# Choice and placing of rows in parts of two operations, one part per quarter batch, in a fused attention and mixture-of-experts kernel

## Chip, cores and metric

One NeuronCore of a Trainium2 chip. The metric is the device time of one execution in microseconds (us). PE is TensorE, DVE is VectorE, ACT is ScalarE, POOL is GpSimd and SP is SyncE, which issues most transfers.

## What is computed

A layer with 16 batches of 128 tokens of width 128. First comes attention with 16 heads whose scores pass a 3 x 3 convolution, with taps computed from a context; then a mixture of 32 experts, two per token, with a limit of 154 rows (CAP) per expert. What matters here, cut from the reference:

```python
x = x + tanh(g_xattn[0]) * xattn(layernorm(x), ctx_1024, ...)
x = x + tanh(g_ffn[0]) * ffn(layernorm(x), ...)
...
logits = xt @ gate_w + gate_b
top_w, top_i = top_k(softmax(logits), 2)
...
pos_all = cumsum(one_hot(flat_e, E), axis=0) - 1
pos = take_along_axis(pos_all, flat_e[:, None], axis=1)[:, 0]
valid = pos < C
xe = zeros((E, C, D)).at[flat_e, pos_d].add(x_rep, mode='drop')
he = gelu(einsum('ecd,edf->ecf', xe, w1) + b1)
ye = einsum('ecf,efd->ecd', he, w2) + b2
...
y = (y_flat.reshape(T, K, D) * w[..., None]).sum(axis=1)
```

So each token's two experts have to be chosen, its place among that expert's rows found by counting the tokens ahead of it, and its row sent there, before that expert can run.

## The kernel before

After a context stage, a loop written out by hand runs over quarter batches: step (b, hg) is quarter hg (four heads) of batch b, and `run_causal` goes through 16 x 4 of them and 28 more that finish what lags behind. Every engine has a function `step` whose order is its instruction order; semaphores connect the engines.

In one quarter, PE computes scores (lines 1236 and 1237), transposes the exponentials of two quarters ago (1243) and multiplies those of three quarters ago with the values (1256). DVE takes the score maximum (956) and joins it with the one of the band (959), and ACT takes the exponentials (722). In quarters 0 to 2 DVE prepares the taps of batch b+2 (920, 922). In quarter 3, PE transposes the sums of batch b-1 (1286) once ACT has copied them (741, which stands on ACT behind the exponentials of quarter 2 and line 704), and DVE normalises them (971 to 978). POOL forms the products of batch b+1 for the band (588, 592), which PE takes in quarter 2 of batch b (1224), and the tail sums of batch b-1 (613 to 617).

The rows that the experts need follow with a lag. Batch b-3 gets its sum with x and its statistics (946, 493, 498) on DVE, its deviation (468, 470) on POOL, and is normalised on DVE (502). POOL copies it (474), PE transposes it, ACT copies the transpose (737), and the logits follow (1182, 510). Batches are handled in groups, GROUPS: two of four batches, then four of two. For a group, `choose` on DVE picks the first (k = 0) and the second expert (k = 1) in some six operations each; the counts of tokens per expert go on from batch to batch (`add_counts` on POOL, or on DVE for groups from batch LONG on); PE sums them (`places`, into bank 0); `place` turns them into row addresses in six operations on DVE; and `scatter_rows` on POOL sends each batch's two sets of rows by an indirect transfer (481). CHOICE, PLACE and SCATTER are the tables that put these into steps. A whole half of a choice stands in quarter 1 of a batch and a whole placing in quarter 2 or 3. On DVE they come last in their step, so ahead of the next quarter's maximum.

POOL's step, all in quarter 0: counts, products, tail sums, the deviation of batch b-3, the copy of batch b-4, the bias of batch b-1 (583), then the row transfers of SCATTER[b].

When all transfers have landed, SP loads ten tiles of rows (438). PE transposes each into a bank (1304, called in `slots`), DVE copies it (1136) and its addresses (1137), and 32 experts follow, with two groups of matmuls each (1417, 1425). All tiles use bank 6, so one transpose waits for the copy of the one before it; the first expert's matmul stands on PE behind the first four.

Of the kernel before, what the change touches and what calls it, by code (L numbers as in the profile page):

```python
# [10 lines left out]
ALU = mybir.AluOpType  # L11
ACT = mybir.ActivationFunctionType
AX = mybir.AxisListType
# [73 lines left out]
def program(nc, a, out, xs_d, ys_d, kern_d, kd, qd):  # L87
    ctx = ExitStack()
    with ctx:
# [421 lines left out]

        def choose(dve, g, k):

            n, w = GROUPS[g]
            these = slice(n, n + w)
            lgs = lg[:, n % 8:n % 8 + w, :]
            wide = [128, w, E]
            levels = down[:].rearrange("p (o e) -> p o e", o=1).broadcast_to(wide)
            links = [LINKS[g] + k * (5 if w == 4 else 4)]
# [6 lines left out]
            if k:  # L526
                link(dve.scalar_tensor_tensor(lgs, oh[:, 0, these, :], -BIG, lgs, ALU.mult, ALU.add))
            else:
                dve.wait_ge(s["c_lgsb"], n + w)
            link(dve.tensor_reduce(top[:, k, these], lgs, AX.X, ALU.max))  # L530
            if w == 4:
                link(dve.tensor_tensor(rank[:], lgs, top[:, k, these].rearrange("p (b o) -> p b o", o=1).broadcast_to(wide), ALU.is_ge))
                link(dve.tensor_tensor(rank[:], rank[:], levels, ALU.mult))
            else:
                for u in range(w):
                    ins = dve.scalar_tensor_tensor(rank[:, u, :], lg[:, n % 8 + u, :], top[:, k, n + u:n + u + 1], down[:], ALU.is_ge, ALU.mult)
                link(ins)
            link(dve.tensor_reduce(left[:, k, these], rank[:, 0:w, :], AX.X, ALU.max))
            chosen = dve.tensor_tensor(oh[:, k, these, :], levels, left[:, k, these].rearrange("p (b o) -> p b o", o=1).broadcast_to(wide),
                                       ALU.is_equal)  # L540
            if k == 0:
                link(chosen)
                return
            chosen.then_inc(s["c_chosen"], 1)
            dve.wait_ge(s["c_chosen"], g + 1)
            dve.tensor_tensor(cnt[:, these, :], oh[:, 0, these, :], oh[:, 1, these, :], ALU.add).then_inc(s["c_cnt"], 1)
            if n >= LONG:
# [5 lines left out]
        def place(dve, g):  # L553

            n, w = GROUPS[g]
            these = slice(n, n + w)
            links = [g * 5]

            def link(ins):
                ins.then_inc(s["c_pos"], 1)  # L560
                links[0] = links[0] + 1
                dve.wait_ge(s["c_pos"], links[0])

            dve.wait_ge(s["c_posps"], g + 1)
            before_them = bank[0][:, 0:w * E].rearrange("p (o b e) -> p o b e", o=1, e=E).broadcast_to([128, 2, w, E])
            link(dve.tensor_tensor(r1[:, :, 0:w, :], oh[:, :, these, :], before_them, ALU.mult))
            link(dve.tensor_reduce(pos[:, :, these], r1[:, :, 0:w, :], AX.X, ALU.add))
            link(dve.tensor_tensor(q1[:, :, these], pos[:, :, these], code[:, :, these], ALU.subtract))
            link(dve.scalar_tensor_tensor(q1[:, :, these], left[:, :, these], -float(STRIDE), q1[:, :, these], ALU.mult, ALU.add))
            link(dve.scalar_tensor_tensor(q1[:, :, these], pos[:, :, these], float(CAP), q1[:, :, these], ALU.is_lt, ALU.mult))  # L570
            dve.scalar_tensor_tensor(qi[:, :, these], code[:, :, these], float(E * STRIDE), q1[:, :, these], ALU.add,  # L571
                                     ALU.add).then_inc(s["c_place"], 1)

# [11 lines left out]
        def pool_causal(pool):  # L585
# [265 lines left out]
        def dve_any(dve):  # L851
# [43 lines left out]
            for i in range(B // 2):  # L895
# [5 lines left out]
                for g, (n, w) in enumerate(GROUPS):  # L901
                    if n + w == i * 2 + 2:
                        for k in range(2):
                            choose(dve, g, k)
            for g in range(len(GROUPS)):
                place(dve, g)

        def dve_causal(dve):
# [30 lines left out]
            def step(c, b, hg, u):  # L939
# [44 lines left out]
                for g in range(len(GROUPS)):  # L984
                    for k in range(2):
                        if hg == 1 and CHOICE[g][k] == b:
                            choose(dve, g, k)
                    if PLACE[g] == (b, hg):
                        place(dve, g)

# [3 lines left out]
        def _(dve):  # L994
# [158 lines left out]
            for j in range(NEED[2]):  # L1153
                slots(0, j)
            run_experts(dve, turn)
# [61 lines left out]
        def pe_causal(pe):  # L1217
# [13 lines left out]
            def step(c, b, hg, u):  # L1231
# [42 lines left out]
                for g in range(len(GROUPS)):  # L1274
                    if PLACE[g] == (b, hg + 1):
                        if there(b - 2, B):
                            pe.wait_ge(s["c_o"], b - 1)
                        places(pe, g)
                if hg == 3 and there(b - 1, B):
                    pe.wait_ge(s["c_o4sb"], b)  # L1280
                    wait(pe, s["c_o"], b - 1)
                    for g in range(len(GROUPS)):
                        if PLACE[g][0] == b:
                            pe.wait_ge(s["c_pos"], g * 5 + 1)
                    for g in range(HG):
# [16 lines left out]
        def _(pe):  # L1302
# [142 lines left out]
            for j in range(NEED[2]):  # L1445
                slots(0, j)
            first(0, 0, 0)
# [61 lines left out]
```

## Time and profile before

| | us |
|---|---|
| median of 3 runs | 392.06 (391.56 to 395.09) |
| profiled execution | 392.22 |
| its span, first to last instruction | 390.4 |
| PE busy | 308.2 (79%) |
| DVE busy | 256.2 (66%) |
| ACT busy | 213.3 (55%) |
| POOL busy | 174.4 (45%) |

The mean granted clock of TensorE is 0.892 of full speed. Busy shares are means over stages with different limits: context stage, loop over batches, the stretch in which the last rows are chosen and sent, experts, output. Times in the rows are us from the span's start.

### The profile page before, as it was taken

What the parts mean: (1) busy time and instruction counts of PE and PEld (TensorE: products, weight loads), DVE (VectorE), ACT (ScalarE), POOL (GpSimd) and SP (SyncE); (2) the same over time, 40 slices, a digit from 0 to 9 for tenths busy, and PEclk for the clock granted to TensorE, in tenths of its full rate; (3) what the DMA queues carried; (4) which work ended last, traced back from release to release, by engine and by line L of the source; (5) the groups of instructions that cost most, each with busy time, mean ns of one, the idle gap of its engine ahead of it and who ended that gap; (6) DMA issues with size and microseconds to landing.
All of it is one profiled execution on the core that took longest, in us unless ns stands there. A gap on an engine that the chain in (4) does not pass through costs nothing.

```text
span 390.4 us, 7845 instructions
## 1 busy us (share of the span) xinstructions
PE 308.2 (79%) x2169; PEld 226.1 (58%) x2169; DVE 256.2 (66%) x946; ACT 213.3 (55%) x672; POOL 174.4 (45%) x331
## 2 busy tenths in 40 slices
PE   2749889799999999897988879952119999999900
PEld 1528646565656666465655556531009999999900
DVE  0999755677778888966989767775512444444337
ACT  1048664588878888755876658730014555555500
POOL 4025500534345555523586464776630555544520
PEclk9969896999999999988999889975558999999965
DMA  7897864365543212112221220111124989894137
GB/s 210 202 321 255 277 243 122 112 193 170 168 130 88 62 50 64 32 40 64 63 56 41 67 74 9 34 30 35 36 77 108 314 261 315 272 317 141 42 122 221
DMA packets 61542, 53.09 MB, mean 136 GB/s; under 512 B 8159, under 2 KB 50063, under 8 KB 61327
## 3 DMA queue, kind: packets, MB, share of 16 engines
q1 hardware_dynamic: 56814, 46.70, 39.7%
q0 software_dynamic: 2304, 4.74, 3.6%
q10 hardware_dynamic: 2384, 1.18, 1.1%
q8 instruction: 17, 0.28, 0.3%
q14 instruction: 23, 0.19, 0.2%
HBM read 34.63 MB, written 16.81 MB: 132 GB/s over the span
## 4 chain that ended last, share of the span: by engine, by line
PE 51%; DVE 16%; ACT 9%; POOL 7%; DMA 7%; issue 6%; SPq 2%; DVEq 0%; ACTq 0%; POOLq 0%
PE bank L1425 9%; PE bank L1417 9%; PE bank L1237 8%; PE bank L1304 5%; POOL xs_d L481 4%; DVE room L956 4%; ACT p L722 3%; PE bank L1256 3%; PE bank L1236 2%; PE bank L1243 2%; PE bank L1327 2%; ACT room L704 2%; PE bank L1345 2%; PE bank L1286 2%; DMA histb<-in_histb 2%
## 5 line engine op out<-in xcount | busy, mean ns | idle before, releaser
L722 ACT ACTIVATE p<-bank,room 128x128 f32<-128x128 f32 x256 | 73.1, 371 | 16.0 <-DVE room L959 14.6
L1237 PE MATMUL bank<-eh_all,pre 128*128 128x512 f32 x128 | 67.8, 613 | 0.0
L837 ACT ACTIVATE room<-bank,b 128x154 f32<-128x154 f32 x128 | 39.3, 390 | 43.5 <-PE bank L1417 43.5
L693 POOL DMA_INDIRECT ys_d<-eh_all,dest x40 | 38.3, 957 | 49.4 <-DVE eh_all L1142 48.8
L956 DVE TENSOR_REDUCE room<-bank 128x4 f32<-128x512 f32 x64 | 44.1, 689 | 16.6 <-PE bank L1237 16.1
L716 ACT ACTIVATE pT<-bank 128x512 f32<-128x512 f32 x64 | 38.3, 599 | 29.4 <-PE bank L1243 28.2
L1243 PEld LDWEIGHTS bank<-ident,p 128*128 128x128 f32 x256 | 32.3, 142 | 34.5 <-issue 31.8
L1417 PE MATMUL bank<-room,w1r 128*128 128x154 f32 (+1 forms) x256 | 40.0, 300 | 0.0
L1425 PE MATMUL bank<-room,w2r 128*128 128x154 f32 x256 | 39.0, 295 | 0.1
L1243 PE MATMUL bank<-ident,p 128*128 128x128 f32 x256 | 38.6, 273 | 0.0
L1417 PEld LDWEIGHTS bank<-room,w1r 128*128 128x128 f32 x256 | 35.9, 195 | 0.1
L1256 PE MATMUL bank<-pT,vflat 128*32 128x128 f32 x512 | 27.4, 286 | 10.7 <-ACT room L741 10.1
L1425 PEld LDWEIGHTS bank<-room,w2r 128*128 128x128 f32 x256 | 34.9, 190 | 0.3 <-issue 0.3
L613 POOL TENSOR_TENSOR room<-vflat,room 128x128 f32<-128x128 f32 x16 | 6.5, 406 | 59.7 <-ACT room L726 59.7
L1146 DVE TENSOR_SCALAR eh_all<-bank,b 128x154 f32<-128x154 f32 x32 | 12.1, 378 | 26.1 <-PE bank L1425 26.1
L1237 PEld LDWEIGHTS bank<-eh_all,pre 128*128 128x128 f32 x128 | 25.6, 200 | 2.6 <-issue 0.3
L1236 PE MATMUL bank<-near_b,ident_b 128*128 128x512 bf16 x64 | 25.4, 397 | 1.5 <-ACT p L722 1.1
L592 POOL TENSOR_TENSOR pre<-room,pre 128x128 f32<-128x128 f32 (+1 forms) x64 | 26.0, 436 | 0.0
L1256 PEld LDWEIGHTS bank<-pT,vflat 128*32 128x32 f32 x512 | 10.1, 108 | 22.4 <-ACT room L741 14.3
L588 POOL TENSOR_TENSOR room<-headmask,room 128x320 f32<-128x320 f32 x16 | 12.2, 760 | 23.7 <-ACT pre L789 13.4
L481 POOL DMA_INDIRECT xs_d<-xn,qi x16 | 16.4, 1026 | 13.3 <-DVE qi L571 7.5
L650 POOL COPY eh_all<-room 128x256 f32 x16 | 8.9, 587 | 28.2 <-ACT room L763 28.1
(211 smaller groups left out, 627.7 us busy)
## 6 DMA issues: line engine op xcount, KB each, us to landing
w1r<-in_w SPq DMA_DIRECT2D x32, 256.0 KB, 4.3
w2r<-in_w SPq DMA_DIRECT2D x32, 256.0 KB, 3.8
kd<-pre SPq DMA_DIRECT2D x12, 256.0 KB, 3.5
eh_all<-kd SPq DMA_DIRECT2D x64, 48.0 KB
pre<-qd SPq DMA_DIRECT2D x64, 48.0 KB
xs_d<-in_c_bg SPq DMA_DIRECT2D x1, 2580.0 KB, 11.2
x<-xs_d SPq DMA_DIRECT2D x40, 64.5 KB, 2.6
ys_d<-zeros SPq DMA_DIRECT2D x8, 256.0 KB, 3.1
```

Source lines behind the costliest of these rows:

```text
L481: pool.indirect_dma_start(xs_d, bass.IndirectOffsetOnAxis(ap=qi[:, k, m:m + 1], axis=0), rows[:, m, :], None).then_inc(s["st_xs"], 16)
L693: pool.indirect_dma_start(ys_d, bass.IndirectOffsetOnAxis(ap=dest[:, g:g + 1], axis=0), yrow[g % RING], None).then_inc(st_ys[g % RING], 16)
L716: act.activation(pT[hg % 2][:].rearrange("p h t -> p (h t)"), bank[4 + hg % 2][:], ACT.Copy).then_inc(s["c_pT"], 1)
L722: ins = act.activation(p[hg % 2][:, hh, :], bank[2 + hg % 2][:, hh * T:(hh + 1) * T], ACT.Exp, bias=nm[u][:, h:h + 1])
L837: ins = act.activation(he[u % 2][:, c, :], bank[2 * (u % 2) + c // 2][:, (c % 2) * CAP:(c % 2 + 1) * CAP], ACT.Gelu, bias=b1[:, e, c:c + 1])
L956: dve.tensor_reduce(nraw[:, hs], bank[2 + hg % 2][:].rearrange("p (h t) -> p h t", h=GHEADS), AX.X, ALU.max, negate=True).then_inc(s["dve_ ...
L1236: pe.matmul(bank[2 + hg % 2][:], ident_b[:], near_b[:].rearrange("p h t -> p (h t)"), start=True, stop=False)
L1237: pe.matmul(bank[2 + hg % 2][:], qs[u][:, hg, :], kbd[u][:, :, hg, :], start=False, stop=True).then_inc(s["c_conv"], 1)
L1243: ins = pe.transpose(bank[4 + hg % 2][:, hh * T:(hh + 1) * T], p[hg % 2][:, hh, :], ident[:])
L1256: ins = pe.matmul(bank[6][32 * hh:32 * hh + 32, g * T:(g + 1) * T], vflat[:, first:first + 32], pT[g % 2][:, hh, :], start=True, stop=True)
L1417: ins = pe.matmul(bank[2 * (u % 2) + c // 2][:, (c % 2) * CAP:(c % 2 + 1) * CAP], w1r[:, u, c * 128:c * 128 + 128], xeT[:, bass.ds(e * STR ...
L1425: ins = pe.matmul(bank[4 + u % 2][:, 0:CAP], w2r[:, u, c, :], he[u % 2][:, c, :], start=c == 0, stop=c == FC - 1)
```

## The change

Both halves of a choice become six parts of about two operations, `choose(dve, g, part)`, and a placing three parts of two, `place(dve, g, part)`. The tables CHOOSE_AT and PLACE_AT put parts into steps (b, hg). For the two groups of four batches a choice is spread over six quarters with one part each (of batches 8 and 9, and of 12 and 13), and a placing over three (from quarter 2 of batch 10, and of batch 14). Later groups have parts in ones, threes or sixes. The masking of the first expert moves from the second half into the first. A wait for the operation before now stands at the head of an operation rather than behind the one it waits for. SCATTER moves each row's transfers about a batch later. LONG goes from 12 to 8, so DVE counts all groups of two batches, and POOL those of four at the start of steps 10 and 14. The first four tiles of experts are transposed into banks 4 to 7.

```diff
-CHOICE = [(8, 9), (12, 13), (14, 15), (16, 16), (18, 18), (20, 20)]
-PLACE = [(10, 2), (14, 2), (16, 2), (17, 2), (18, 3), (20, 3)]
-SCATTER = {10: (0,), 11: (1,), 12: (2,), 13: (3,), 14: (4, 5), 15: (6, 7), 16: (8, 9), 17: (10, 11), 19: (12, 13), 21: (14, 15)}
+CHOOSE_AT = {(8, 1): (0, (0,)), (8, 2): (0, (1,)), (8, 3): (0, (2,)), (9, 0): (0, (3,)), (9, 1): (0, (4,)), (9, 2): (0, (5,)),
+             (12, 1): (1, (0,)), (12, 2): (1, (1,)), (12, 3): (1, (2,)), (13, 0): (1, (3,)), (13, 1): (1, (4,)), (13, 2): (1, (5,)),
+             (14, 3): (2, (0,)), (15, 0): (2, (1,)), (15, 1): (2, (2,)), (15, 2): (2, (3,)), (15, 3): (2, (4,)), (16, 0): (2, (5,)),
+             (16, 3): (3, (0, 1, 2)), (17, 0): (3, (3, 4, 5)), (18, 1): (4, (0, 1, 2)), (18, 2): (4, (3, 4, 5)),
+             (20, 1): (5, (0, 1, 2, 3, 4, 5))}
+PLACE_AT = {(10, 2): (0, (0,)), (10, 3): (0, (1,)), (11, 0): (0, (2,)), (14, 2): (1, (0,)), (14, 3): (1, (1,)), (15, 0): (1, (2,)),
+            (16, 2): (2, (0, 1, 2)), (17, 2): (3, (0, 1, 2)), (18, 3): (4, (0, 1, 2)), (20, 3): (5, (0, 1, 2))}
+COUNTS = {10: 0, 14: 1}
+SCATTER = {11: (0,), 12: (1,), 13: (2,), 14: (3,), 15: (4, 5), 16: (6, 7), 17: (8,), 18: (9, 10, 11), 19: (12, 13), 21: (14, 15)}
...
-LONG = 12
+LONG = 8
...
+FIRST_BANKS = [4, 5, 6, 7]
...
-        def choose(dve, g, k):
+        def choose(dve, g, part):
...
             def link(ins):
                 ins.then_inc(s["c_route"], 1)
                 links[0] = links[0] + 1
-                dve.wait_ge(s["c_route"], links[0])
...
+            if part in (0, 3):
+                after()
+                link(dve.tensor_reduce(top[:, k, these], lgs, AX.X, ALU.max))
+                if w == 4:
+                    after()
+                    link(dve.tensor_tensor(rank[:], lgs, top[:, k, these].rearrange("p (b o) -> p b o", o=1).broadcast_to(wide), ALU.is_ge))
+            elif part in (1, 4):
+                after()
+                if w == 4:
+                    link(dve.tensor_tensor(rank[:], rank[:], levels, ALU.mult))
...
+                after()
+                link(dve.tensor_reduce(left[:, k, these], rank[:, 0:w, :], AX.X, ALU.max))
...
+                if k == 0:
+                    link(chosen)
+                    after()
+                    link(dve.scalar_tensor_tensor(lgs, oh[:, 0, these, :], -BIG, lgs, ALU.mult, ALU.add))
+                    return
...
-                for g, (n, w) in enumerate(GROUPS):
-                    if n < LONG and PLACE[g][0] == b:
-                        for m in range(n, n + w):
-                            add_counts(pool, m)
+                if b in COUNTS:
+                    n, w = GROUPS[COUNTS[b]]
+                    for m in range(n, n + w):
+                        add_counts(pool, m)
...
+                if (b, hg) in CHOOSE_AT:
+                    g, parts = CHOOSE_AT[b, hg]
+                    for part in parts:
+                        choose(dve, g, part)
+                if (b, hg) in PLACE_AT:
+                    g, parts = PLACE_AT[b, hg]
+                    for part in parts:
+                        place(dve, g, part)
...
             for j in range(NEED[2]):
-                slots(0, j)
+                dve.wait_ge(s["xeT_ps"], j + 1)
+                dve.tensor_copy(xeT[:, j * 128:(j + 1) * 128], bank[FIRST_BANKS[j]][:, 0:128]).then_inc(s["xeT_sb"], 1)
+                dve.tensor_copy(dest[:, j:j + 1], xg[:, j, D:]).then_inc(s["dest_ready"], 1)
...
+            def first_slots(j):
+                pe.wait_ge(ld_xg[j], 16)
+                transpose(bank[FIRST_BANKS[j]][:, 0:128], xg[:, j, 0:D]).then_inc(s["xeT_ps"], 1)
...
             for j in range(NEED[2]):
-                slots(0, j)
+                first_slots(j)
```

## Rows read from the trace of the kernel before

**Rows 1.** The page's chain that ended last, shares of the span by engine.

```profile
PE 51%; DVE 16%; ACT 9%; POOL 7%; DMA 7%; issue 6%; SPq 2%; DVEq 0%; ACTq 0%; POOLq 0%
```

**Rows 2.** Stretches from:to, batches 7 to 13: length, busy per engine (instructions), clock, transfers.

```profile
core 0: us, PE busy (x) PEld busy (x) DVE busy (x) ACT busy (x) POOL busy (x), PEclk, DMA share, GB/s
145.62:155.97 10.35, 10.25 (x82) 6.48 (x81) 9.12 (x31) 8.59 (x29) 5.26 (x13) 1.00 0.22 62
155.97:169.76 13.79, 11.90 (x82) 7.64 (x81) 10.40 (x36) 8.57 (x29) 5.24 (x13) 0.88 0.18 53
169.76:183.73 13.97, 11.85 (x82) 7.71 (x81) 10.32 (x37) 8.57 (x29) 6.37 (x17) 0.88 0.15 45
183.73:194.19 10.46, 10.36 (x84) 6.58 (x83) 9.64 (x36) 8.67 (x29) 4.05 (x9) 1.00 0.15 42
194.19:207.02 12.83, 11.34 (x94) 7.13 (x93) 11.74 (x32) 9.14 (x30) 10.46 (x21) 1.00 0.29 79
207.02:220.61 13.59, 11.03 (x70) 6.70 (x69) 11.22 (x36) 7.97 (x28) 7.28 (x15) 0.87 0.20 56
220.61:234.70 14.09, 11.96 (x82) 7.78 (x81) 9.96 (x37) 8.56 (x29) 8.24 (x19) 0.88 0.18 51
```

**Rows 3.** Timeline of DVE in batch 6; in brackets the idle time before, and its releaser.

```profile
137.25 0.69 DVE L956 TENSOR_REDUCE room<-bank 128x4 f32<-128x512 f32 x1 [0.27 <-PE bank L1237]
...
142.41 0.69 DVE L956 TENSOR_REDUCE room<-bank 128x4 f32<-128x512 f32 x1 [0.22 <-PE bank L1237]
...
143.35 0.35 DVE L964 TENSOR_TENSOR room<-room 128x32 f32<-128x32 f32 x1
...
144.18 0.17 DVE L971 TENSOR_TENSOR rsum<-bank,room 128x16 f32<-128x16 f32 x1 [0.48 <-PE bank L1286]
```

**Rows 4.** Timeline of PE: its waits in batches 8, 11 and 12.

```profile
165.38 0.43 PE L1256 MATMUL bank<-pT,vflat 128*32 128x128 f32 x8 [1.89 <-ACT room L741]
...
200.59 1.10 PE L1224 MATMUL bank<-pre,room 128*96 128x130 f32 x8 [1.44 <-ACT xcT L737]
...
216.28 0.43 PE L1256 MATMUL bank<-pT,vflat 128*32 128x128 f32 x8 [2.32 <-ACT room L741]
```

**Rows 5.** Stretches: both halves of group 0's choice, and its placing; columns as above.

```profile
160.08:161.96 1.88, 1.88 (x22) 1.50 (x21) 1.71 (x7) 1.05 (x4) 1.40 (x4) 1.00 0.00 0
173.87:175.99 2.12, 2.12 (x23) 1.71 (x22) 1.91 (x9) 1.05 (x4) 1.49 (x4) 1.00 0.00 0
190.18:191.76 1.58, 1.48 (x14) 0.66 (x12) 1.41 (x8) 1.53 (x5) 0.00 (x0) 1.00 0.44 124
```

**Rows 6.** Timeline of batch 11 and the start of batch 12, DVE and POOL.

```profile
195.30 2.41 DVE L920 TENSOR_SCALAR room<-room,taps 128x128 f32<-128x128 f32 x3
...
204.21 1.54 DVE L964 TENSOR_TENSOR room<-room 128x32 f32<-128x32 f32 x1
...
204.74 1.65 POOL L592 TENSOR_TENSOR pre<-room,pre 128x128 f32<-128x128 f32 x4
...
207.81 0.68 DVE L920 TENSOR_SCALAR pre<-room,taps 128x128 f32<-128x128 f32 x3
```

**Rows 7.** Stretches after the loop: all engines, then POOL alone three times, then DVE alone.

```profile
255.51:287.00 31.49, 7.16 (x46) 5.08 (x38) 16.92 (x86) 4.09 (x10) 21.65 (x35) 0.54 0.11 36
...
256.11:259.07 2.96, 2.80 (x9) 0.84 0.05 14
260.36:265.22 4.86, 3.94 (x4) 0.50 0.13 41
265.84:266.93 1.09, 1.01 (x4) 0.50 0.11 34
...
255.36:261.81 6.45, 5.74 (x28) 0.71 0.05 12
```

**Rows 8.** Loads of expert tiles (KB each, us to landing), their issues, the first expert's matmuls.

```profile
x<-xs_d SPq DMA_DIRECT2D x10, 64.5 KB, 1.9
...
288.34 4.63 SPq L438 DMA_DIRECT2D x<-xs_d  x10
...
293.18 2.37 PE L1417 MATMUL bank<-room,w1r 128*128 128x154 f32 x8
```

More of the change, by code:

```diff
@@ L518, in choose, with after @@
             levels = down[:].rearrange("p (o e) -> p o e", o=1).broadcast_to(wide)
-            links = [LINKS[g] + k * (5 if w == 4 else 4)]
+            k = part // 3
+            links = [LINKS[g] + ((0, 2, 4, 6, 8, 10) if w == 4 else (0, 1, 3, 5, 6, 8))[part]]
+            def after():
+                wait(dve, s["c_route"], links[0])
             def link(ins):
@@ L523, in link @@
                 links[0] = links[0] + 1
-                dve.wait_ge(s["c_route"], links[0])
-            if k:
-                link(dve.scalar_tensor_tensor(lgs, oh[:, 0, these, :], -BIG, lgs, ALU.mult, ALU.add))
-            else:
[L529 to L546, printed above, removed]
@@ L547, in choose @@
-            if n >= LONG:
+            if part == 0:
+                dve.wait_ge(s["c_lgsb"], n + w)
+            if part in (0, 3):
[8 more added lines that the diff above has]
+                    link(dve.tensor_tensor(rank[:], rank[:], levels, ALU.mult))
+                else:
+                    for u in range(w):
+                        ins = dve.scalar_tensor_tensor(rank[:, u, :], lg[:, n % 8 + u, :], top[:, k, n + u:n + u + 1], down[:], ALU.is_ge, ALU.mult)
+                    link(ins)
+                after()
+                link(dve.tensor_reduce(left[:, k, these], rank[:, 0:w, :], AX.X, ALU.max))
+            else:
+                after()
+                chosen = dve.tensor_tensor(oh[:, k, these, :], levels, left[:, k, these].rearrange("p (b o) -> p b o", o=1).broadcast_to(wide),
+                                           ALU.is_equal)
+                if k == 0:
+                    link(chosen)
+                    after()
+                    link(dve.scalar_tensor_tensor(lgs, oh[:, 0, these, :], -BIG, lgs, ALU.mult, ALU.add))
+                    return
+                chosen.then_inc(s["c_chosen"], 1)
+                dve.wait_ge(s["c_chosen"], g + 1)
+                dve.tensor_tensor(cnt[:, these, :], oh[:, 0, these, :], oh[:, 1, these, :], ALU.add).then_inc(s["c_cnt"], 1)
@@ L548, in choose @@
+            if n >= LONG and part == 5:
                 dve.wait_ge(s["c_cnt"], g + 1)
@@ L551, in choose, with place, after @@
                     dve.tensor_tensor(csum[:, m + 1, :], csum[:, m, :], cnt[:, m, :], ALU.add).then_inc(s["c_csum"], 1)
-        def place(dve, g):
+        def place(dve, g, part):
             n, w = GROUPS[g]
             these = slice(n, n + w)
-            links = [g * 5]
+            links = [g * 5 + 2 * part]
+            def after():
+                wait(dve, s["c_pos"], links[0])
             def link(ins):
@@ L561, in link @@
                 links[0] = links[0] + 1
[L562 to L572, printed above, removed]
+            if part == 0:
+                dve.wait_ge(s["c_posps"], g + 1)
+                before_them = bank[0][:, 0:w * E].rearrange("p (o b e) -> p o b e", o=1, e=E).broadcast_to([128, 2, w, E])
+                after()
+                link(dve.tensor_tensor(r1[:, :, 0:w, :], oh[:, :, these, :], before_them, ALU.mult))
+                after()
+                link(dve.tensor_reduce(pos[:, :, these], r1[:, :, 0:w, :], AX.X, ALU.add))
+            elif part == 1:
+                after()
+                link(dve.tensor_tensor(q1[:, :, these], pos[:, :, these], code[:, :, these], ALU.subtract))
+                after()
+                link(dve.scalar_tensor_tensor(q1[:, :, these], left[:, :, these], -float(STRIDE), q1[:, :, these], ALU.mult, ALU.add))
+            else:
+                after()
+                link(dve.scalar_tensor_tensor(q1[:, :, these], pos[:, :, these], float(CAP), q1[:, :, these], ALU.is_lt, ALU.mult))
+                after()
+                dve.scalar_tensor_tensor(qi[:, :, these], code[:, :, these], float(E * STRIDE), q1[:, :, these], ALU.add,
+                                         ALU.add).then_inc(s["c_place"], 1)
         def places(pe, g):
@@ L902, in dve_any @@
                     if n + w == i * 2 + 2:
-                        for k in range(2):
-                            choose(dve, g, k)
+                        for part in range(6):
+                            choose(dve, g, part)
             for g in range(len(GROUPS)):
-                place(dve, g)
+                for part in range(3):
+                    place(dve, g, part)
         def dve_causal(dve):
@@ L983, in step @@
                     stage(dve, b - 3, 1 - u)
[L984 to L989, printed above, removed]
+                if (b, hg) in CHOOSE_AT:
+                    g, parts = CHOOSE_AT[b, hg]
+                    for part in parts:
+                        choose(dve, g, part)
+                if (b, hg) in PLACE_AT:
+                    g, parts = PLACE_AT[b, hg]
+                    for part in parts:
+                        place(dve, g, part)
             run_causal(dve, step)
@@ L1273, in step @@
                     transpose_rows(pe, b - 4, u)
[L1274 to L1278, printed above, removed]
+                if PLACE_AT.get((b, hg + 1), (0, (1,)))[1][0] == 0:
+                    if there(b - 2, B):
+                        pe.wait_ge(s["c_o"], b - 1)
+                    places(pe, PLACE_AT[b, hg + 1][0])
                 if hg == 3 and there(b - 1, B):
@@ L1281, in step @@
                     wait(pe, s["c_o"], b - 1)
-                    for g in range(len(GROUPS)):
-                        if PLACE[g][0] == b:
-                            pe.wait_ge(s["c_pos"], g * 5 + 1)
+                    if (b, 2) in PLACE_AT:
+                        pe.wait_ge(s["c_pos"], PLACE_AT[b, 2][0] * 5 + 1)
                     for g in range(HG):
```

## The prediction

> **What bounds the kernel now.** I began with the chain of work that ended last [rows 1]: TensorE (PE) holds half of it, VectorE (DVE) 16%. That is a mean over stages, so I next cut the attention loop into batches, from one first score maximum (line 956) to the next [rows 2]. The reader should see two kinds of batch. Batch 7 takes 10.35 us with PE busy for 10.25: PE sets the pace. Batches 8, 9, 12 and 13 take 13.79, 13.97, 13.59 and 14.09. These are the four that hold half a choice of a group of four batches, and their granted clock is 0.87 or 0.88 instead of 1.00. Batch 11 takes 12.83 at full clock, and batch 10, which holds a whole placing, only 10.46.
>
> The PE rows with their idle time show the way it happens [rows 4]. The choice stands on DVE ahead of the next maximum; ScalarE's exp waits for that maximum; the copy of line 741 stands behind the exp; PE's line 1256 waits for the copy, 1.89 us in batch 8 and 2.32 in batch 12, and something between in the other two. Behind each of the four the granted clock goes from 2.4 to 1.2 GHz for a while, which is what the 0.87 and 0.88 are; behind the wait of 1.44 in batch 11 it does not. So batch 8 loses 13.79 - 10.35 = 3.44: 1.89 of waiting and 1.55 of slow clock.
>
> DVE itself has little room. In an undisturbed batch it idles 0.27 us before the maximum of quarter 1, 0.22 before that of quarter 3 and 0.48 before line 971 [rows 3], and not at all before that of quarter 2: 0.97 in all.
>
> Behind the loop lies a stretch of 31.49 us [rows 7] with PE at 7.16 busy and POOL at 21.65: POOL's row transfers, with waits of POOL between them. Then the experts start [rows 8], and they run at PE's pace to the end, so what comes earlier at their first matmul comes earlier at the end.
>
> **Part 1: choice in parts.** Nothing is removed: the halves of a choice take 1.88 and 2.12 us on DVE [rows 5], and the same twelve operations come back as six parts of 4.00 / 6 = 0.67, three per batch. Queued behind each part is the next maximum, hence exp, hence PE. I follow one pair of batches (8, 9):
> - Batch 8, quarter 1: no idle there, so 0.67 goes through exp and line 741 to PE.
> - Quarter 2: 0.67, against the 0.22 and 0.48 of idle time behind it: covered.
> - Quarter 3: 0.67, behind line 978, so it delays the next batch's maximum.
> - Batch 9, quarter 0: 0.67 less 0.27. Quarter 1: 0.67, no cover. Quarter 2: covered as above.
>
> The parts on the path sum to 0.67 + 0.67 + 0.40 + 0.67 = 2.41 a pair. If that idle time isn't there when it is wanted, the cost is the whole 4.00. PE meets the 2.41 in three pieces, one in batch 8 and two in batch 9 (ahead of lines 1224 and 1256), the longest near 1 us, below the 1.44 after which the clock stayed up. So I book no clock loss: 20.70 + 2.41 = 23.1 a pair, against 27.76 (batches 8 and 9) and 27.68 (12 and 13).
>
> **What the parts run into.** POOL's products (line 588, and 1.65 us of line 592 [rows 6]) take 2.4 us in every batch, in quarters 2 and 3 where nothing holds them up. DVE operations that read SBUF stretch beside them: the three of line 920 from 0.68 to 2.41, line 964 from 0.35 in a calm batch [rows 3] to 1.54. One meeting is therefore worth 0 to 1.73. Batch 11 shows both at once, and its 2.48 over batch 7 is their sum: 1.73, and 1.19 of which the 0.48 of idle time behind covers a part, leaving 0.75. In batches 8 and 9 the parts of quarter 2 come up against the products: 0.7 for the pair, nearer to 0, since a part can also wait while DVE would have idled. In 12 and 13 a row transfer precedes the products and shifts them by its 2.4 us onto line 964, twice, with the cover mostly used up: 1.9 for the pair, between 2 x 0.75 and 2 x 1.19. So 23.8 and 25.0: gains of 3.9 and 2.7.
>
> **Part 2: placing in parts, and transfers one batch later.** A placing of four batches is 1.58 us [rows 5] and cost batch 10 only 0.1, since POOL's products, held behind a transfer, were out of its way. In parts its first pair (0.9) loses about 0.2 in quarter 2, the second (0.4) all of it in quarter 3, the third 0.4 less 0.27 in quarter 0 of batch 11: 0.7. In return POOL no longer waits for the placing at the end of step 10, and its products of that step no longer meet line 920 in batch 11 (the 2.41). But the counts of group 0 now stand until the last part of the choice in batch 9, quarter 2, and push the products behind them toward the start of batch 10: 0.5, between 0 and 1.73. The second meeting of batch 11 stays: 0.75. So batches 10 and 11 become 20.70 + 0.7 + 0.5 + 0.75 = 22.65, against 23.29: gain 0.6. Batch 14 has no taps to compute and swallows its parts. The loop gains 3.9 + 2.7 + 0.6 = 7.2.
>
> SP's queue is passed by nothing, but its query stores wait for DVE's taps and so leave up to 2.4 us later; what they feed is needed a batch later, and if that cover failed it would be those 2.4 us, once a pair.
>
> **Part 3: the tail.** Here the change gives something back. Two rows (four transfers) fewer are sent before 255.51, because every row leaves a batch later. Four transfers with their gaps take 4.86 [rows 7], 1.26 each on POOL's path. Counted from 255.51, POOL then has: tail sums, deviation, copy and bias 2.96; transfers of rows 6 and 7 4.86; deviation and copy 1.09; row 8, two transfers, 2.3; 1.09; rows 9 to 11, 7.4; a copy 0.3; and twice 4.86, with some 0.2 of issue before each group, 1.1: 30.8. Counting moved to DVE saves POOL its four counts. Today's waits of POOL for placings vanish, because all groups are then placed in time. One new wait appears: row_mean of batch 14 now stands on DVE behind both halves of the choice of batches 10 and 11. Today DVE takes 6.45 for that choice, the normalising of batch 13, a placing, the sums of batch 15 and the statistics of batch 14 [rows 7]. In the new order all of it but the row_mean of batch 13 follows that batch's deviation, which ends some 2.2 into POOL's list, and two counts (0.4) are added: row_mean is done at about 9.2. POOL's list reaches its deviation at 2.96 + 0.2 + 4.86 = 8.0, so it waits 1.2, with the semaphores 1.5; bounds 0 and 3. So 32.3 instead of 31.49: a loss of 0.8.
>
> **Part 4: first tiles in four banks.** Today each transpose waits for the copy of the one before it, and the first expert's matmul, behind the fourth, begins at 293.18 [rows 8]. With a bank each they wait only for their loads: ten issues in 4.63 us from 288.34, so the fourth is issued at 289.7 and lands 1.9 later, at 291.6, and with the transpose itself (0.3) the matmul starts at 291.9. Gain 1.3; 0 if the loads land as slowly as the transposes run now, and 1.5 at best.
>
> **Sum.** 7.2 - 0.8 + 1.3 = 7.7. The profiled execution took 392.22 (span 390.4 and 1.8 around it), 0.16 above the median of the runs: 392.2 - 7.7 = 384.5.
>
> **Rivals.**
> - The clock still falls. The waits of a pair follow each other closely and add up to 2.4; if together they bring the clock down, each fall costs 1.55 [rows 2, 4], two to four of them 3 to 6: 387.5 to 390.5. For it: 1.89 sufficed. Against it: 1.44 in one piece did not, and mine are broken up.
> - The parts disappear altogether. DVE was 9.12 of 10.35 busy in batch 7; as the only bound it would need 11.1 in each of four batches and 10.4 in the other two, 65.2 instead of 78.7, and the rest as above: 392.2 - 13.5 + 0.8 - 1.3 = 378.2. Against it: no idle time before the maximum of quarter 2.
> - Slower: the parts meet POOL. At 1.73 a meeting, beyond the ones booked, four to five eat the whole gain and seven make it slower by 1%; of some twenty parts in the loop half lie in quarters 2 and 3, and eight meetings more give 384.5 + 13.8 = 398.3. Against it: maxima read PSUM and stayed at 0.69, and a part of two small operations has fewer chances to wait than three taps. The Trainium skill, in "GPSIMD Engine Reference", section 1 (Specifications), says that GpSimd shares its SBUF interfaces with VectorE and contends with instructions in a two-port mode or with two SBUF inputs; the rows agree for lines 920 and 964, and by that rule the parts' two-input operations are the ones exposed.
> - It does not do what it says: the last two deviations still stand behind transfers (four and two of them), and DVE's order ahead of them costs more than 1.5. At the upper bound, 3 us, and with all choices of the tail as late, the tail loses 3 instead of 0.8: 386.7.
>
> **Chances.** Forecast 0.56, clock 0.17, parts disappear 0.12, slower 0.07, tail 0.08. One per cent, 3.9 us, is about what a measurement of this kernel can tell from no change; the border of faster is 388.1. Forecast, vanishing parts, most of the tail case and a third of the clock case lie below it: 0.80; 0.14 within; 0.06 slower. The range runs from 380.0, between forecast and vanishing parts, to 390.5, most of the clock case.
>
> **What would show it.** In the profile after: batches 8 and 9, 12 and 13 near 11.5 to 12.5 with the clock at 1.00; no PE wait of 1.8 or more; batch 11 without the 2.41 of line 920; POOL's stretch after the loop at 32 us with no wait for line 571 but one for line 498; first expert matmul 1.3 earlier against the end of the row transfers. It is wrong if the clock row still dips in the choice batches, or if DVE's operations in the parts run well over 0.4 each.

## The result, and the profile after

The changed kernel takes 378.62 us (median of 4 runs, 377.86 to 380.64) against 391.81 beside it, a ratio of 0.9653 [0.9589, 0.9717]. The forecast was 384.5 with a range of 380.0 to 390.5: the sign is right, the gain some 1.7 times what was booked, and the time lies below the range. The profiled execution took 378.72, its span is 376.9, its mean granted clock 0.906. Executions of one kernel fall into a fast and a slow state; ratios are of fast ones, and the only trace of a slow one below is that of the run with whole halves (394.45, against a median of 388.71). The start of batch 0 moves by up to 4 us between the traces of this document (75.1 to 79.0), whose context stage is the same, so stretches from batch 8 on are compared below, not spans.

Stretches of the changed kernel, as in [rows 2, 7]: batches 8 to 13 by the first score maximum (now line 987), from the last row transfer of step 15 to the end of the last of all, and from there to the first expert's matmul.

```profile
core 0: us, PE busy (x) PEld busy (x) DVE busy (x) ACT busy (x) POOL busy (x), PEclk, DMA share, GB/s
155.89:167.08 11.19, 10.64 (x87) 6.75 (x90) 10.48 (x38) 8.71 (x30) 5.20 (x13) 1.00 0.19 58
167.08:177.83 10.75, 9.82 (x78) 6.22 (x77) 9.35 (x37) 8.46 (x29) 5.86 (x17) 1.00 0.18 55
177.83:188.50 10.67, 10.35 (x84) 6.70 (x84) 9.80 (x36) 8.71 (x29) 5.40 (x14) 1.00 0.18 52
188.50:199.09 10.59, 10.43 (x86) 6.61 (x88) 9.48 (x33) 8.72 (x30) 7.35 (x15) 1.00 0.27 77
199.09:210.90 11.81, 10.82 (x88) 6.88 (x86) 11.46 (x38) 9.24 (x30) 7.66 (x16) 1.00 0.24 69
210.90:222.01 11.11, 9.54 (x74) 5.93 (x77) 9.84 (x37) 7.87 (x28) 7.19 (x17) 1.00 0.21 62
...
242.80:274.41 31.61, 6.52 (x36) 4.77 (x36) 17.95 (x93) 3.27 (x8) 24.73 (x35) 0.53 0.14 44
274.41:279.44 5.03, 1.52 (x4) 0.81 (x5) 0.92 (x6) 0.00 (x0) 0.00 (x1) 0.50 0.35 86
```

Look at the lengths and the clock together. The four choice batches took between 13.59 and 14.09 [rows 2] and now take between 10.75 and 11.81, and none of the six batches has a clock below 1.00. Batches 8 to 13 sum to 66.12 instead of 78.73: 12.6 us, where 7.2 were forecast. The stretch behind the loop is 31.61 (31.49 [rows 7]), and the first expert comes 5.03 behind it. Before, the last transfer ended at 287.00 [rows 7] and the first expert's matmul began at 293.18 [rows 8], 6.18 later: 1.15 gained. DVE's share of the chain that ended last went from 16% [rows 1] to 20%, while PE's stayed at half.

| stretch | before | after | change | forecast |
|---|---|---|---|---|
| batches 8 and 9 | 27.76 | 21.94 | -5.82 | -3.9 |
| batches 10 and 11 | 23.29 | 21.26 | -2.03 | -0.6 |
| batches 12 and 13 | 27.68 | 22.92 | -4.76 | -2.7 |
| behind the loop | 31.49 | 31.61 | +0.12 | +0.8 |
| to the first expert | 6.18 | 5.03 | -1.15 | -1.3 |

The longest waits of PE in batches 8, 9, 12 and 13, as in [rows 4]:

```profile
163.92 0.42 PE L1291 MATMUL bank<-pT,vflat 128*32 128x128 f32 x8 [0.49 <-ACT room L771]
...
175.09 0.43 PE L1291 MATMUL bank<-pT,vflat 128*32 128x128 f32 x8 [0.70 <-ACT room L771]
...
206.93 0.43 PE L1291 MATMUL bank<-pT,vflat 128*32 128x128 f32 x8 [0.78 <-ACT room L771]
...
215.60 1.10 PE L1259 MATMUL bank<-pre,room 128*96 128x130 f32 x8 [0.55 <-ACT xcT L767]
...
218.91 0.43 PE L1291 MATMUL bank<-pT,vflat 128*32 128x128 f32 x8 [0.70 <-ACT room L771]
```

The 1.89 of batch 8 is 0.49, and the 2.32 of batch 12 is 0.78, the longest wait of PE that is left in batches 8 to 13. How a part now stands on DVE (batch 8, then lines of batches 11 and 12):

```profile
157.87 0.69 DVE L987 TENSOR_REDUCE room<-bank 128x4 f32<-128x512 f32 x1 [0.28 <-PE bank L1272]
...
160.01 0.24 DVE L540 TENSOR_REDUCE top<-lg 128x4 f32<-128x128 f32 x1
160.29 0.29 DVE L543 TENSOR_TENSOR rank<-lg,top 128x128 f32<-128x128 f32 x1
160.50 0.68 DVE L987 TENSOR_REDUCE room<-bank 128x4 f32<-128x512 f32 x1
...
162.80 0.48 DVE L509 TENSOR_SCALAR xn<-x,mv,rs 128x128 f32<-128x128 f32 x1
163.20 0.56 DVE L547 TENSOR_TENSOR rank<-rank,down 128x128 f32<-128x128 f32 x1
163.79 0.29 DVE L553 TENSOR_REDUCE left<-rank 128x4 f32<-128x128 f32 x1
163.99 0.68 DVE L987 TENSOR_REDUCE room<-bank 128x4 f32<-128x512 f32 x1
...
165.19 0.17 DVE L1002 TENSOR_TENSOR rsum<-bank,room 128x16 f32<-128x16 f32 x1
...
189.29 0.67 DVE L951 TENSOR_SCALAR room<-room,taps 128x128 f32<-128x128 f32 x3
...
207.57 1.53 DVE L995 TENSOR_TENSOR room<-room 128x32 f32<-128x32 f32 x1
```

The first part occupies 160.01 to 160.50, 0.49, not the booked 0.67: the next maximum starts 0.21 behind the start of the part's last operation, before that one ends. The six parts of batches 8 and 9 take 0.49, 0.79, 0.53, 0.52, 0.49 and 0.46 from their start to that of what follows, 3.28 together instead of 4.00. In quarter 2 the normalising of line 509 takes 0.48. Line 1002 no longer waits 0.48 as line 971 did [rows 3]: the parts fill that idle time. The 2.41 of batch 11 [rows 6] is 0.67; the 1.54 of line 964 stays, as 1.53.

### The profile page after: what moved, and what is told of

Read it like the earlier page. It is cut to its first block, busy times and chain, and to the rows that moved or that the text cites. A ratio compares the mean times of both kernels' runs of the same rounds, so it can differ in the third digit from the quotient of the medians.

```text
span 376.9 us, 7826 instructions
## 1 busy us (share of the span) xinstructions
PE 299.3 (79%) x2148; PEld 221.4 (59%) x2169; DVE 254.6 (68%) x950; ACT 213.6 (57%) x672; POOL 173.7 (46%) x327
## 4 chain that ended last, share of the span: by engine, by line
PE 50%; DVE 20%; ACT 10%; POOL 8%; issue 6%; DMA 5%; DVEq 1%; SPq 0%; ACTq 0%; POOLq 0%
PE bank L1454 9%; PE bank L1462 9%; PE bank L1272 8%; PE bank L1337 5%; DVE room L987 5%; POOL xs_d L488 5%; ACT p L752 4%; PE bank L1291 3%; ACT room L734 3%; PE bank L1278 2%; PE bank L1360 2%; ACT room L771 2%; PE bank L1319 2%; DVE pre L953 2%; DMA histb<-in_histb 2%
## 5 line engine op out<-in xcount | busy, mean ns | idle before, releaser
L1272 PE MATMUL bank<-eh_all,pre 128*128 128x512 f32 x128 | 65.3, 592 | 1.6 <-issue 0.8
L1272 PEld LDWEIGHTS bank<-eh_all,pre 128*128 128x128 f32 x128 | 24.5, 191 | 2.4 <-issue 0.3
L1337 PE MATMUL bank<-ident,x 128*128 128x128 f32 x40 | 11.7, 296 | 13.1 <-DMA x<-xs_d 13.1
L1175 DVE COPY eh_all<-bank 128x128 f32<-128x128 f32 x40 | 11.5, 288 | 14.7 <-PE bank L1337 14.6
```

Of the source, the lines that this page charges most:

```text
L1272: pe.matmul(bank[2 + hg % 2][:], qs[u][:, hg, :], kbd[u][:, :, hg, :], start=False, stop=True).then_inc(s["c_conv"], 1)
L1337: return pe.transpose(dst, src, ident[0:src.shape[0], 0:src.shape[0]])
```

## The experiments

Every ratio is to the kernel before, measured beside the run.

**Where the gain comes from.** Both halves of the choices of batches 0 to 7 whole again, all else as changed:

```diff
-CHOOSE_AT = {(8, 1): (0, (0,)), (8, 2): (0, (1,)), (8, 3): (0, (2,)), (9, 0): (0, (3,)), ...
+CHOOSE_AT = {(8, 1): (0, (0, 1, 2)), (9, 1): (0, (3, 4, 5)), (12, 1): (1, (0, 1, 2)), (13, 1): (1, (3, 4, 5)), ...
```

> The changed kernel with one thing undone: both halves of the choices of the two groups of four batches stand whole again in quarter 1 of batches 8, 9, 12 and 13. Cover theory (a part of two operations disappears in VectorE's idle time, so TensorE hardly waits and keeps its clock): these four batches go back to 13 to 14 us with one TensorE wait of 1.6 or more and a granted clock near 0.88 in each, and the time rises by 9 to 11 us, to 387.5 to 389.5. Rival (the waits were moved, so the same twelve operations are cheaper wherever they stand): a rise of less than 3.

Measured: 388.71, 0.9922 [0.9888, 0.9956]. Batches 8 and 9 are 14.83 and 13.68. Batches 12 and 13, and PE's wait in each:

```profile
209.87:223.73 13.86, 11.37 (x77) 7.14 (x71) 11.37 (x37) 8.60 (x29) 7.67 (x16) 0.88 0.20 58
223.73:237.71 13.98, 11.52 (x80) 7.76 (x81) 9.93 (x36) 8.57 (x29) 8.19 (x19) 0.88 0.18 52
```
```profile
219.35 0.43 PE L1287 MATMUL bank<-pT,vflat 128*32 128x128 f32 x8 [2.44 <-ACT room L767]
...
233.34 0.42 PE L1287 MATMUL bank<-pT,vflat 128*32 128x128 f32 x8 [2.08 <-ACT room L767]
```

The long wait and the slow clock come back together, much as the kernel before had them [rows 2, 4], and with them most of the time: by the ratios, 2.7% of the 3.5% gained. The opposite run, the kernel before with these choices alone in parts:

```diff
-CHOICE = [(8, 9), (12, 13), (14, 15), ...
+CHOOSE_AT = {(8, 1): (0, (0,)), ..., (9, 2): (0, (5,)), (12, 1): (1, (0,)), ..., (13, 2): (1, (5,)), (14, 1): (2, (0, 1, 2)), ...
```

> The kernel before with only the choice of the two groups of four batches in six parts; placings whole and at their old places, row transfers at their old times, counts on POOL, one bank for the tiles. Cover theory: 9.5 to 11.5 us faster than before, 380 to 382, batches 8 and 9 together near 22, batch 11 still near 12.8. Rival (the later row transfers and the split placing carry a good part of the gain): 4 to 7 us faster, as I had booked for batches 8, 9, 12 and 13.

Measured: 381.86, 0.9735 [0.9674, 0.9795]. Batches 8 to 14 are 11.18, 10.76, 10.46, 12.83, 11.81, 11.10 and 10.29: the choice batches are those of the changed kernel, while batch 11 keeps its length and its stretched taps:

```profile
192.94 2.40 DVE L946 TENSOR_SCALAR room<-room,taps 128x128 f32<-128x128 f32 x3
```

So the split of the choice carries 10.6 of the loop's 12.6. The 2.2 of batch 11 come with the later transfers and the placing in parts together; no run takes these two apart. The four banks alone, in the kernel before:

```diff
-                slots(0, j)
+                first_slots(j)
```

> The kernel before with only the first four tiles of experts in four banks. If that part is worth what the two traces say (5.03 instead of 6.18 us from the end of the row transfers to the first expert's matmul): 1.0 to 1.3 us faster than before, 390.5 to 391. Rival (the head start is lost at the slow clock of the first matmuls): within 0.4 of before.

Measured: 391.04, 0.9979 [0.9938, 1.0021], 0.3 below the median of the kernel before: the time tells no change, and doesn't decide between the two expectations. In the trace the first expert comes 5.05 behind the last transfer instead of 6.18. The loop of this kernel is that of the kernel before, and its batch 8 shows something else:

```profile
164.41 0.43 PE L1259 MATMUL bank<-pT,vflat 128*32 128x128 f32 x8 [1.89 <-ACT room L742]
```
```profile
154.99:167.12 12.13, 10.19 (x81) 6.46 (x81) 10.41 (x36) 8.57 (x29) 5.24 (x13) 1.00 0.18 52
167.12:181.14 14.02, 11.86 (x81) 7.46 (x81) 10.32 (x37) 8.57 (x29) 6.37 (x17) 0.88 0.20 52
```

The same wait of 1.89 stands there, and this time the clock stays at 1.00 and the batch takes 12.13 instead of 13.79. So the 1.55 of slow clock that the prediction counts in batch 8 isn't there in every execution.

**What a part costs.** With each wait behind the operation it waits for, as before (the wait at the head of the next stays as well):

```diff
                 ins.then_inc(s["c_route"], 1)
                 links[0] = links[0] + 1
+                dve.wait_ge(s["c_route"], links[0])
```

> The changed kernel with the wait for each linked operation put back directly behind it, so that the next maximum starts only when the part's last operation is through. If my 0.67 for a part was too much because that wait is gone (a part then ends some 0.15 earlier): 1.5 to 2.5 us slower than the changed kernel. If the parts are covered by idle time anyway: slower by less than 0.6.

Measured: 382.45, 0.9757 [0.9701, 0.9812], 3.8 above the 378.62 of the changed kernel and more than either expectation. Batches 8 and 9 are 23.20, and POOL's wait behind the loop is 1.74. But each link is waited for twice here, so another run drops the waits at the head:

```diff
             def after():
-                wait(dve, s["c_route"], links[0])
+                pass
```

> Edit: the changed kernel, with each wait of the parts behind the operation it waits for and none at the head of the next: the run that put waits behind kept the one at the head too, so that each link was waited for twice, which in a part's middle was 0.35 from start to start instead of 0.28. My theory (what shortens a part from 0.67 to 0.49 is that the next maximum no longer waits for the end of the part's last operation): the middle is 0.28 to 0.32 again, the end of a part 0.32 instead of 0.21, so a part is about 0.62, batches 8 and 9 together 22.3 to 22.9 (21.94 changed, 23.20 with two waits), and the time is 380 to 381.5. Rival (the second wait made the difference, and the place of a single wait is worth nothing): batches 8 and 9 at 21.9 to 22.1 and the time within 0.5 of the changed kernel's.

Measured: 381.47, 0.9741 [0.9683, 0.9799], beside the changed kernel itself:

> Edit: none, the changed kernel itself beside the run with single waits. All theories: 378 to 379, batches 8 and 9 together at 21.9.

That gave 378.73, 0.9681 [0.9624, 0.9738], with 21.92 for batches 8 and 9. The intervals overlap; the trace is clearer. Batches 8 and 9 with single waits behind, and the first part there:

```profile
155.61:167.27 11.66, 10.76 (x91) 6.79 (x90) 10.74 (x37) 8.83 (x30) 5.33 (x13) 1.00 0.19 59
167.27:178.56 11.29, 9.85 (x79) 6.31 (x72) 9.60 (x37) 8.35 (x29) 6.16 (x17) 1.00 0.18 52
```
```profile
159.73 0.25 DVE L541 TENSOR_REDUCE top<-lg 128x4 f32<-128x128 f32 x1
160.01 0.29 DVE L544 TENSOR_TENSOR rank<-lg,top 128x128 f32<-128x128 f32 x1
160.34 0.69 DVE L989 TENSOR_REDUCE room<-bank 128x4 f32<-128x512 f32 x1
```

The middle of the part is 0.28 as in the changed kernel; its end is 0.33 instead of 0.21, and the part 0.61. The pair is 22.95, a hair over what my theory expected and far from the rival's 22.1; the place of one wait is worth 1.0 us there. Batches 12 and 13 take 22.94 with it and 22.89 without, but quarter 0 of batch 14, from maximum to maximum, then takes 1.98 instead of 1.59: a delay at the end of batch 13 is made up there, so 0.4 of the cost lies behind the cut. The Trainium skill, "VectorE: DVE Perf Modes", section "The DRAIN you can't avoid", reports that a semaphore after each of eight copies cost nothing over one after the last. Between the two operations of a part a wait stands in both versions, so these rows don't test it there; behind the last one, where an operation that needs nothing of it is next, they show a cost of 0.12.

**Is DVE the bound?** One more operation in each part, 0.25 to 0.29 long:

```diff
+                dve.tensor_reduce(q2[:, 1, these], lgs, AX.X, ALU.max)
```

> The changed kernel with one more operation ahead of each of the twelve parts in batches 8, 9, 12 and 13: a maximum over the logits into a place that nobody reads, 0.25 to 0.3 us, 1.7 us of VectorE work a pair. If VectorE is now the bound of these batches, each pair grows by 1.4 to 1.7. If idle time still covers the parts, by less than 0.7. My own price (nothing covered in quarters 1 and 3) says 1.1.

Measured: 381.65, 0.9758 [0.9681, 0.9834]. Batches 8 and 9 grow by 1.29 to 23.23, 12 and 13 by 0.50, and quarter 0 of batch 14 by another 0.40. The first figure lies between the 1.1 and the 1.4 that were expected. But from its start to that of the next an added operation takes 0.17 to 0.20, not its length, so the six of a pair add 1.10: in the first pair all of it reaches the end, and DVE's order is the bound there. In the second a fifth or so is covered.

**How long may a piece be?** The same choice in four pieces instead of six:

```diff
-(8, 1): (0, (0,)), (8, 2): (0, (1,)), (8, 3): (0, (2,)), (9, 0): (0, (3,)), (9, 1): (0, (4,)), (9, 2): (0, (5,)), ...
+(8, 1): (0, (0, 1)), (8, 3): (0, (2,)), (9, 1): (0, (3, 4)), (9, 2): (0, (5,)), ...
```

> The changed kernel with the first four operations of each half of a choice of groups 0 and 1 in one piece in quarter 1 (about 1.1 us) and the last two where they are or one quarter on. If the clock is what makes long pieces dear (a TensorE wait of 1.44 kept it up, 1.89 did not): the single waits come to 1.0 to 1.4, the clock stays at 1.00, and the four batches cost 0 to 1.5 more in all. Rival (waits that follow each other add up for the clock): the clock falls in two or more of the four, 3 to 6 us slower than the changed kernel.

Measured: 380.94, 0.9757 [0.9672, 0.9842]. First and last of the four long waits of PE, and the batches they stand in:

```profile
163.97 0.43 PE L1287 MATMUL bank<-pT,vflat 128*32 128x128 f32 x8 [1.14 <-ACT room L767]
...
219.78 0.43 PE L1287 MATMUL bank<-pT,vflat 128*32 128x128 f32 x8 [1.44 <-ACT room L767]
```
```profile
155.29:167.12 11.83, 10.69 (x88) 6.74 (x90) 10.25 (x37) 8.60 (x30) 5.34 (x13) 1.00 0.18 56
...
211.29:222.53 11.24, 9.80 (x79) 6.19 (x72) 9.61 (x38) 8.49 (x29) 7.58 (x18) 1.00 0.20 61
```

Four waits of 1.14 to 1.44 leave the clock at 1.00, in all four batches. These take 1.27 more than in the changed kernel, where the four waits sum to 2.67 and not to 5.40: no more than the waits grew.

**What the transfers cost.** Rows 0 to 2 held until step 14, so that no transfer stands ahead of the products in batches 11 to 13:

```diff
-SCATTER = {11: (0,), 12: (1,), 13: (2,), 14: (3,), ...
+SCATTER = {14: (0, 1, 2, 3), ...
```

> The changed kernel with the row transfers of batches 0 to 2 taken out of steps 11 to 13 and put into step 14, so that GpSimd's products stand at their usual place. I had booked 0.75 for batch 11 and 1.9 for 12 and 13: if that was right, these three batches shrink by 2 to 2.7 in all. If I overbooked, as their lengths suggest (10.59, 11.81, 11.11 against 10.35, 11.19, 10.75 without a transfer): by 1.0 to 1.3. The end comes later by itself, since step 14 then has eight transfers: 5 to 8 us slower as a whole.

Measured: 381.22, 0.9754 [0.968, 0.9828]; in the loop, batches 11 to 13:

```profile
190.36:200.47 10.11, 10.01 (x80) 6.31 (x79) 9.15 (x33) 8.69 (x29) 5.29 (x13) 1.00 0.20 58
200.47:211.65 11.18, 10.69 (x88) 6.75 (x90) 10.47 (x38) 8.69 (x30) 5.19 (x13) 1.00 0.22 59
211.65:222.39 10.74, 9.86 (x79) 6.21 (x77) 9.34 (x37) 8.44 (x29) 5.85 (x17) 1.00 0.19 55
```

They are shorter by 0.48, 0.63 and 0.37, together 1.48 where 2.65 (0.75 and 1.9) had been booked, and batches 12 and 13 now equal 8 and 9. Of the 1.48, 0.37 come back in quarter 0 of batch 14 (1.95 against 1.58). The total is worse all the same, by 2.6 where 5 to 8 were expected: POOL has those transfers to do in step 14, and the last one of all ends 119.70 behind the start of batch 8 against 118.52 in the changed kernel.

**A better version.** A first attempt sent two rows more before the stretch behind the loop, with the choices and placings of later groups moved ahead:

```diff
-PLACE_AT = {..., (14, 2): (1, (0,)), (14, 3): (1, (1,)), (15, 0): (1, (2,)), (16, 2): (2, (0, 1, 2)), ...
+PLACE_AT = {..., (14, 1): (1, (0,)), (14, 2): (1, (1,)), (14, 3): (1, (2,)), (16, 1): (2, (0, 1, 2)), ...
-SCATTER = {..., 13: (2,), 14: (3,), 15: (4, 5), 16: (6, 7), 17: (8,), 18: (9, 10, 11), ...
+SCATTER = {..., 13: (2, 3), 14: (4, 5), 15: (6, 7), 16: (8, 9), 17: (10,), 18: (11,), ...
```

> An attempt at a faster version: the changed kernel with the placing of group 1 in quarters 1 to 3 of batch 14, the choice of group 2 from quarter 0 of batch 14 on, group 2 and 3 placed in quarter 1, and two rows per step sent from step 13 on, so that four transfers fewer are left after the loop; TensorE's wait for the placing is adapted. If the tail is bound by the row transfers, it ends 3 us earlier (28.5 instead of 31.6): 375 to 376.5. If VectorE's chain of the last choices is what counts there: within 1 us of the changed kernel.

Measured: 378.68, 0.9716 [0.9638, 0.9794]: no gain. From the last transfer of step 15 to the last of all it is 27.2 instead of 31.6, but that first transfer itself ends 3.5 later, counted from the start of batch 8 (90.4 against 86.9 in the changed kernel). The row that shows why is one on POOL, whose transfer of step 14 waits for a placing that DVE finishes late, with the tail sums queued behind it:

```profile
234.32 1.07 POOL L483 DMA_INDIRECT xs_d<-xn,qi  x1 [4.80 <-DVE qi L596]
```

Two smaller steps then ran beside the changed kernel. In the first, row_mean of batch 14 goes ahead of half a choice on DVE:

```diff
-(17, 0): (3, (3, 4, 5))
+(17, 1): (3, (3, 4, 5))
```

> Edit: the changed kernel, with the second half of the choice of batches 10 and 11 one quarter later, so that row_mean of batch 14 stands ahead of it on DVE. My reading (POOL's idle time of 0.95 us ahead of the deviation of batch 14 is on the path of the tail): that wait goes, the stretch from the end of the loop's last row transfers to the last transfer of all shrinks from 31.61 to about 30.7, and the time falls by 0.9, to about 377.7. Rival (POOL would wait for something else at once, such as the placing of the next group, which is now later): the stretch stays within 0.3 of 31.6 and the time stays at 378.6.

The second also places batches 4 to 7 a little earlier and sends one row more by the end of the loop:

```diff
-(14, 2): (1, (0,)), (14, 3): (1, (1,)), (15, 0): (1, (2,)),
+(14, 1): (1, (0,)), (14, 2): (1, (1, 2)),
-SCATTER = {..., 14: (3,), 15: (4, 5), 16: (6, 7), 17: (8,), 18: (9, 10, 11), ...
+SCATTER = {..., 14: (3, 4), 15: (5, 6), 16: (7, 8), 17: (9,), 18: (10, 11), ...
```

> Edit: as the run with row_mean first, and the placing of batches 4 to 7 stands in quarters 1 and 2 of batch 14, in two pieces, so that one more row (two transfers) is sent by the end of the loop: rows 3 and 4 in step 14, 5 and 6 in step 15, 7 and 8 in 16, 9 in 17, 10 and 11 in 18. My reading (the tail is POOL's list of transfers, about 1.2 us each): the stretch behind step 15 falls by a further 2.4 or less, DVE's choice taking over as its bound; 1 to 2 of that remain, so 376 to 377.5. Rival (as in the earlier attempt, POOL waits for the placing inside step 14 and holds back the tail sums that batch 14's normalising needs): batch 14 grows by over 1 us and the time is no better than with row_mean first.

> Edit: none, the changed kernel itself, as the measure for the two runs beside it on the same chip. All theories: within 0.5% of 378.6, the stretch behind the loop at 31.6, POOL's wait ahead of the deviation of batch 14 at 0.95.

Measured: changed kernel 378.38, 0.9719 [0.968, 0.9759]; row_mean first 377.27, 0.9677 [0.9646, 0.9708]; both 376.62, 0.9653 [0.9617, 0.9689]. The stretches from the last transfer of step 15 to the last of all are 31.40, 30.73 and 29.36; the last is this row:

```profile
244.24:273.60 29.36, 5.96 (x38) 4.01 (x36) 18.12 (x94) 3.72 (x10) 22.90 (x34) 0.58 0.13 42
```

The best version is 1.8 below the changed kernel in the median, with intervals that just overlap. Its last stretch begins with one row less to send; counted from the start of batch 8, its last transfer ends at 115.85 against 118.19 in the changed kernel beside it, 2.3 earlier.

## Why the prediction was wrong

**The bound, and the way from choice to clock: right in the main.** Whole halves bring back waits of some 2 us and the clock of 0.88; parts take away both. The price of the clock was less certain than booked: the 1.89 of batch 8 cost 1.55 of slow clock in one trace and nothing in another. The likeliest rival, that the clock still falls, did not come: the short waits of a pair left it at 1.00, and so did pieces with waits of up to 1.44.

**The step that failed: the price of a part, "six parts of 4.00 / 6 = 0.67", and the cover it was given.** Without transfers in the way a pair was forecast at 23.1, and took 21.94 and, with the transfers held back, 21.92: 1.2 too much, twice. The average of a whole half holds a wait behind each operation and one operation that takes 0.59 beside one of POOL. In the changed kernel what follows starts before the part's last operation ends, so the six parts take 3.28 and not 4.00. Putting single waits back brings the first pair to 22.95, so this accounts for 1.0 of its 1.2.

The remainder lies, as far as these rows tell, in the cover, which I counted for quarter 2 and, with 0.27, for one quarter 0: batch 8 grew by 0.39 over batch 7 in quarter 1 and 0.44 in quarters 2 and 3 together, where 0.67 and 0.67 were booked, and batch 9 by 0.40 in all, where 1.07 were. All the idle time of two calm batches, 2 x 0.97, taken from 3.28 leaves 1.34; the pair grew by 1.24. I derived 0.67 from the halves alone and gave it no lower end; two operations of 0.25 to 0.29 give 0.50 to 0.58.

**Meetings with POOL: mechanism right, sizes too large.** Products and parts were booked 0.7 in batches 8 and 9, where no such loss is left over; line 547 stretched (0.56), but line 509 shrank from 0.87 in a calm batch to 0.48: in batch 7 it stands beside the first of POOL's products (line 618), in batch 8 beside the later ones (line 622). In 12 and 13, 1.9 was booked and 1.00 measured by the run without transfers; in batch 11, 0.75 and 0.48. The Trainium skill's row on the SBUF interfaces that GpSimd shares with VectorE ("GPSIMD Engine Reference", section 1) agrees with the rows of two-input operations, 0.56 and 1.53; it turned out to matter only at these few places.

**Placing in parts and the counts: 1.2 booked, 0.1 seen.** Without transfers batch 10 takes 10.66 and batch 11 10.11, together 0.07 over two calm batches, so hardly any of the 0.7 for the placing and the 0.5 for the counts arrived.

Price and cover, the meetings and the placing make up the miss in the loop: 1.2 twice, then 0.7, 0.9 and 0.3 of meetings, then 1.1, together 5.4 of the 5.4. They are differences between traces, so the split among them is good to a few tenths, and in batches 12 and 13 it hangs on where the stretch is cut: some 0.4 moves into quarter 0 of batch 14.

**The tail: the wait in the right place, the loss of 0.8 not seen.** The new wait is there, on POOL for row_mean of batch 14:

```profile
251.79 0.19 POOL L475 TENSOR_TENSOR var<-mv,eps 128x1 f32<-128x1 f32 x1 [0.95 <-DVE mv L505]
```

It is 0.95 instead of 1.5, and 0.68 and 0.67 in two other profiles of the same kernel. Apart from it, POOL's list takes 30.7 where 30.8 was added up, so the wait is the term that was too large. The stretch is 31.61, 31.40 and 31.37 in the three profiles, against 31.49 before [rows 7]: no loss, and no sign to be right about. With row_mean ahead of that choice the wait vanishes, and the stretch loses 0.7 against the changed kernel beside it. **The four banks: right** by the traces, 1.15 for 1.3: 4.90 to 5.05 in every trace with four banks, 6.18 and 6.21 in the two with one. How much of it reaches the end can't be told, as the rest takes 97.0 to 98.1 with four banks and 97.2 and 97.7 with one.

With the 5.4 of the loop, the 0.7 too much in the tail (32.3 against 31.61), less the 0.15 at the banks, makes the miss of 5.9.

**The rivals.** What came out is close to "the parts disappear altogether", to which I gave 0.12: DVE as nearly the only bound, 65.2 for batches 8 to 13 against 66.12 measured, 378.2 against 378.6. That its time comes so near is in part luck: it too takes the choice at 4.00 a pair, which makes batches 8 and 9 22.2 (21.94 measured), and it has no meetings with POOL, which leaves 12 and 13 at 22.2 (22.92). I had argued against it with the missing idle time before the maximum of quarter 2. That argument was true, and cost 0.39 in that quarter of batch 8, because idle time in other quarters is made up within the batch. "The parts meet POOL" came true at a few operations, not as a slower kernel, and the tail of "it does not do what it says" did not grow.

## What to carry to other kernels

When work moves from a block into pieces, price a piece by the start-to-start times of its operations and of what follows it, not by the block's average. A wait placed behind an operation holds up whatever is next; at the head of the one that needs it, it lets independent work overlap. Where a late engine also brings down the clock, cutting its block so that no single wait is long saves both, and a transfer queue in order needs each placing checked against the queue's own turn.

## What the runs showed of the hardware that was not expected

Waits of PE of 1.14 to 1.44 us left the granted clock at 2.4 GHz in four batches of one run, one wait in each, and waits of 2.08 and 2.44 in another came with a mean of 0.88. The wait of 1.89 did both: a mean of 0.88 in batch 8 of the kernel before [rows 2, 4], and 1.00 in the same batch of the kernel with four banks alone. So in these traces the length of one wait does not settle the clock by itself; what else does is open. An operation of DVE that follows one it does not need starts 0.21 behind the start of a 0.29 operation, against 0.33 when a wait for that one stands between.
